# Matmuls that nobody reads, issued on TensorE where it waits in the mixer phase

## The chip, the cores and the metric

The kernel runs on the 8 cores of one Trainium2 chip. The cores exchange nothing here: each computes the whole first layer and then its own 256 tokens of the second. The metric is the time in microseconds of the slowest of the eight cores. Engines are named as in the profile: PE is TensorE (PEld its weight loads), DVE is VectorE, ACT is ScalarE, POOL is GpSimd, SP is the engine that issues transfers.

## The reference, cut to what matters

The input has 2048 tokens of 256 features. Layer 0 is a Mamba-2 mixer beside a sum of eight linear maps, layer 1 causal attention beside a mixture of 16 experts and a shared one.

```python
xn = _layernorm(x)
# mixer: z, xBC, dt = xn @ W_in.T ; xBC = silu(causal conv of 4 taps) ; dt = softplus(dt + dt_bias)
# chunked scan over xBC, dt ; y = y + x*D ; y = y*silu(z) ; rms norm ; y @ W_out.T
x = x + mixer(xn) + einsum('btd,rde->bte', xn, factors) / sqrt(8) + bias
xn = _layernorm(x)
x = x + attention(xn) + experts(xn)
```

The change adds nothing to this and takes nothing from it. It concerns the phase in which layer 0 is computed.

## The kernel before, in words

The program has two phases, `mixer_phase` (layer 0, all 2048 tokens on every core) and `own_phase` (layer 1, the core's own tokens). Every engine has one instruction stream, written out by hand, and streams wait for each other by counting semaphores. The phase of interest works on 16 chunks of 128 tokens (`NC`), in 4 blocks of 4 chunks (`NB`, `CH`). Products of float32 operands are made of three products of rounded parts (`mm3`, lines 103 to 105).

PE's stream in `mixer_phase` stands at lines 1142 to 1317. `ring(slot)` fills one of two banks of PSUM in turn and first waits until the slot two before was read. The kinds of slot are `tr` (transposes of the normalized tokens, L1157), `dt` (products with 8 columns), `ch` (six products of 512 columns for 128 channels ahead of the convolution), `z` (the same for the gate), `mix` (the linear maps, 264 columns), `cum` (sums of dt), `kv` and `tr2` (the second layer's keys, values and transposes). `segments(n, q)` makes half of chunk n's decay exponents (L1223 and L1225) for ACT's exponential (L680). `chunk_back(c)` holds the scan's products: L1244 (state), L1250 (diagonal block, 8 heads), L1255 (new state). `y_transposed(c)` transposes the gated result (L1261), which ACT and DVE take apart, and `projected(c)` multiplies it by the output weights.

Ahead of the loop over chunks PE has a prologue: the two `tr` slots of block 0, its `dt`, `ch`, `cum` and `z` slots, and `segments` and `chunk_front` for the first chunks. PE's first inputs come late: DVE normalizes four tiles (L811) once their statistics (L796) and POOL's inverse root (L462) are there. The second half of chunk 1's exponents, `segments(1, 1)`, waits for ACT to read the first half. In the loop, iteration c issues `chunk_back(c)`, then `y_transposed(c - 1)`, then three places of ring slots with `chunk_front(c + 1)`, `segments(c + 2, ...)` and `projected(c - 1)` between them. In iterations 2 and 6 the last slots are the two `tr` of the block after next.

DVE's stream begins with `first_stats`, `first_mean` and `first_norm`, goes on to `low_parts` (L815), `dt_front` (L862), some twenty small steps for dt, the convolution's taps (L839), `chunk_weights` (L927) and `first_norm(1)`.

`never` is a constant 128x128 bfloat16 mask and `ident_b` an identity of the same type. POOL builds both, and adds 11 to `masks_set` in all. `own_phase` already has a function of this kind, `keep_warm` at L1558, whose matmuls (L1561) are 256 columns wide and read by nobody.

Of the kernel before, what the change touches and what calls it, by code (L numbers as in the profile page):

```python
# [20 lines left out]
P = 128  # L21
# [7 lines left out]
BANK = 512  # L29
# [165 lines left out]


NC = T // P

STAGE_COLS = [XT * P, XT * P, ZDT, ZDT, BLK, BLK]
STAGE = [(KD * sum(STAGE_COLS[:n]), w) for n, w in enumerate(STAGE_COLS)]  # L200
STAGE_SIZE = KD * sum(STAGE_COLS)
LAST_STEP = NC + 3
PLACES = range(1, 4)
B_CB, B_XTR, B_SEG, B_YD, B_YO, B_ST, B_RING = 0, 1, 2, 3, 4, 5, 6


def wait(eng, sem, n):

    if n > 0:
        eng.wait_ge(sem, n)  # L210


def block_slots(b):

    return {"tr": [("tr", b, q) for q in range(HALVES)], "dt": [("dt", b, 0)], "mix": [("mix", b, t) for t in range(CH)],
            "ch": [("ch", b, k) for k in range(XT)], "cum": [("cum", b, 0)], "z": [("z", b, n) for n in range(CH)]}

BESIDE = {(NC - 4, 2): [("qp", 0)], (NC + 2, 2): [("qp", 1)]}  # L220
for n in range(KFILLS):
    BESIDE.setdefault((NC - 1 + (n + 4) // 6, (n + 4) % 6 // 2 + 1), []).append((("ka", "kd")[n % 2], n))
for g in range(HKV):
    BESIDE.setdefault((NC + 1, 1 + g // 2), []).append((("qa", "qd")[g % 2], g))

OWN_ROWS = {(NC - 1, 1): [0, 1, 2, 3], (NC - 1, 2): [4, 5, 6], (NC - 1, 3): [7], (NC, 1): [8, 9], (NC, 2): [10], (NC, 3): [11, 12],
            (NC + 1, 1): [13], (NC + 1, 3): [14], (NC + 2, 1): [15]}
OWN_BANKS = (B_SEG, B_CB)  # L230


def slots(c, place):

    b, j = c // CH + 1, c % CH
    out = []
    if place == 2 and 0 <= c - 3 < NC:
        out.append(("kv", c - 3, 0))

    out += {(0, 1): block_slots(0)["mix"] + block_slots(1)["tr"], (0, 2): block_slots(1)["mix"]}.get((c, place), [])  # L240
    if c < NC and b < NB:
        s = block_slots(b)
        out += {(0, 1): s["ch"][:1], (0, 2): s["ch"][1:2], (0, 3): s["ch"][2:3], (1, 1): s["cum"] + s["ch"][3:4], (1, 2): s["ch"][4:],
                (1, 3): s["z"][:1], (2, 1): s["z"][1:2], (2, 2): s["z"][2:3], (2, 3): s["z"][3:]}.get((j, place), [])
    if c < NC and b + 1 < NB:
        s = block_slots(b + 1)
        out += {(3, 1): s["mix"][:2], (3, 2): s["mix"][2:]}.get((j, place), [])
    out += [(kind, 0, n) for kind, n in BESIDE.get((c, place), [])]
    if place == 3 and 0 <= c - 2 < NC:
        out.append(("tr2", c - 2, 0))  # L250
    if place == 3 and j == 2 and c < NC and b + 1 < NB:
        out += block_slots(b + 1)["tr"]
    return out
# [26 lines left out]
def mixer_phase(nc, a, s):  # L280

    ctx = ExitStack()
    with ctx:
        def sb(name, shape, dt=F32):
            return ctx.enter_context(nc.sbuf_tensor(name, shape, dt))

        def sem(name):
            return ctx.enter_context(nc.semaphore(name))

        x, ident, psum = s.x, s.ident, s.psum  # L290
# [23 lines left out]
        never = sb("never", [P, P], BF16)  # L314
# [9 lines left out]
        def half_of(parts, q):  # L324
# [14 lines left out]
        dt, dA = sb("dt", [P, 2, CH * NH]), sb("dA", [P, CH, 4, NH])  # L339
# [28 lines left out]
        masks_set, zeroed, a_exp, a_ready, wo_scaled, fac_sum = (sem(n) for n in (  # L368
            "masks_set", "zeroed", "a_exp", "a_ready", "wo_scaled", "fac_sum"))
        w_hi_ready, zdt_lo_ready, xbc_lo_ready, out_lo_ready = sem("w_hi_ready"), sem("zdt_lo_ready"), sem("xbc_lo_ready"), sem("out_lo_ready")  # L370
        mix_hi_ready, bias_set = sem("mix_hi_ready"), sem("bias_set")
        stats_in, rstd_first, seg_in = sem("stats_in"), sem("rstd_first"), sem("seg_in")
# [6 lines left out]
        xn_hi, ring_act, xc_ready, dt_exp, l_ready, xd_ready, ss_ready, y_hi, xn2_hi, v_out, rope_hi = (sem(n) for n in (  # L379
            "xn_hi", "ring_act", "xc_ready", "dt_exp", "l_ready", "xd_ready", "ss_ready", "y_hi", "xn2_hi_ready", "v_out", "rope_hi"))  # L380
# [762 lines left out]
        def _(pe):  # L1143
            def ring(slot):
# [68 lines left out]
                        i = mm3(nc, bank[:, 0:KV], xn2T_hi[:, here], xn2T_lo[:, here], pw_hi[:, k, :], pw_lo[:, k, :], k == 0, k == KD - 1)  # L1213
                i.then_inc(ring_mm, 1)

            def segments(n, q):

                b, rows = n // CH, slice(n % CH * SEG_ROWS, (n % CH + 1) * SEG_ROWS)
                wait(pe, l_ready, 2 * n + q)
                pe.wait_ge(masks_set, 11)  # L1220
                pe.wait_ge(seg_ready, 2 * b + q + 1)
                pe.wait_ge(line_step, LINE_STEPS * (b + 1))
                nc.tensor.matmul(psum[:, B_SEG, :].rearrange("p (h l) -> p h l", h=NH // 2), s.ident_b[:],  # L1223
                                 never[:].unsqueeze(1).broadcast_to([P, NH // 2, P]), start=True, stop=False)
                nc.tensor.matmul(psum[:, B_SEG, :], seg_left[rows, b % 2, :], seg_right[rows, q * BANK:(q + 1) * BANK],  # L1225
                                 start=False, stop=True).then_inc(seg_mm, 1)
# [12 lines left out]
            def chunk_back(c):  # L1239
                b, tok = c // CH, slice(c % CH * P, (c % CH + 1) * P)  # L1240

                wait(pe, state_ready, c)
                wait(pe, y_lo, c - 1)
                nc.tensor.matmul(psum[:, B_YO, :], cT[:, b % 2, tok], state[:], start=True, stop=True).then_inc(yoff_mm, 1)  # L1244
                pe.wait_ge(m_ready, c + 1)
                pe.wait_ge(xdt_ready, c + 1)
                wait(pe, own_in, c)
                for h in range(NH):
                    here = slice(h * HD, (h + 1) * HD)
                    i = nc.tensor.matmul(psum[:, B_YD, here], lmat[:, c % 2, h * P:(h + 1) * P], xdt[:, here], start=True, stop=True)  # L1250
                i.then_inc(ydiag_mm, 1)
                pe.wait_ge(xw_ready, c + 1)
                pe.wait_ge(cb_ready, c + 1)
                wait(pe, x_done, c - 1)
                nc.tensor.matmul(psum[0:NS, B_ST, :], btok[:], xw, start=True, stop=True).then_inc(state_mm, 1)  # L1255

            def y_transposed(c):
                pe.wait_ge(y_ready, c + 1)
                pe.wait_ge(yoff_in, min(c + 2, NC))
                for k in range(KI):  # L1260
                    i = nc.tensor.transpose(psum[:, B_YO, k * P:(k + 1) * P], zs[:, c // CH % 2, c % CH, k * P:(k + 1) * P], ident[:])  # L1261
                i.then_inc(ytr_mm, 1)

            def projected(c):
                pe.wait_ge(out_lo_ready, 3)
                pe.wait_ge(y_lo, c + 1)
                pe.wait_ge(state_ready, min(c + 2, NC))
                for k in range(KI):
                    i = mm3(nc, psum[:, B_ST, 0:D], yT_hi[:, k, :], yT_lo[:, k, :], wo_hi[:, k, :], wo_lo[:, k, :], k == 0, k == KI - 1)
                i.then_inc(out_mm, 1)  # L1270

            def own_rows(tiles):

                for t in tiles:
                    half, j = divmod(t, KEYS // P)
                    pe.wait_ge(x_done, t + 1)
                    i = nc.tensor.matmul(psum[:, OWN_BANKS[half], 0:D], s.pick[:, PICK_AT - j * OQ:PICK_AT - j * OQ + P], x[:, t, :],
                                         start=j == 0, stop=j == KEYS // P - 1)
                    if j == KEYS // P - 1:
                        i.then_inc(own_mm, 1)  # L1280

            pe.wait_ge(s.ident_ready, 1)
            first = block_slots(0)
            for slot in first["tr"] + first["dt"]:
                ring(slot)
            pe.wait_ge(masks_set, 11)
            for slot in first["ch"] + first["cum"] + first["z"][:2]:
                ring(slot)
            segments(0, 0)
# [1 line left out]
            ring(first["z"][2])  # L1291
            segments(0, 1)
            ring(first["z"][3])
            for q in range(2):
                segments(1, q)
            for c in range(LAST_STEP):
                if c < NC:
                    chunk_back(c)
                if 0 <= c - 1 < NC:
                    y_transposed(c - 1)  # L1300
                for slot in slots(c, 1):
                    ring(slot)
                own_rows(OWN_ROWS.get((c, 1), []))
                if c + 1 < NC:
                    chunk_front(c + 1)
                if c + 2 < NC:
                    segments(c + 2, 0)
                for slot in slots(c, 2):
                    ring(slot)
                own_rows(OWN_ROWS.get((c, 2), []))  # L1310
                if 0 <= c - 1 < NC:
                    projected(c - 1)
                own_rows(OWN_ROWS.get((c, 3), []))
                if c + 2 < NC:
                    segments(c + 2, 1)
                for slot in slots(c, 3):
                    ring(slot)


# [754 lines left out]
```

## Time and profile before

| | |
|---|---|
| median of 3 runs | 515.02 us (514.22 to 516.84) |
| the profiled execution: its own time | 515.76 us |
| its span, slowest core (core 0) | 514.0 us |
| spans of the eight cores | 506.9 to 514.0 us |
| mean granted TensorE clock, core 0 | 0.911 of full |
| PE busy, DVE busy | 88%, 68% of the span |

The profile is that of one execution, and the rows below are of its slowest core, core 0, unless another is named. What lies between span and time is 1.8 us. The mixer phase fills the span up to about 335 us. The clock column gives the rate granted to PE as a share of 2.4 GHz, so 0.50 is 1.2 GHz. It reads 1.00 until the first recorded change of the clock, whatever the clock then was, so ahead of that the spacing of the matmuls has to be read instead.

### The profile page before, as it was taken

The numbers are of one execution on the slowest core, as the hardware profiler recorded it, in microseconds if no ns is written. First come the engines' busy times: TensorE is split into PE (matmuls) and PEld (weight loads), VectorE is DVE, ScalarE is ACT, GpSimd is POOL, SyncE is SP. The second block draws the span as 40 slices with busy tenths as digits, with TensorE's granted clock in tenths as the row PEclk, the third lists the DMA queues.
The fourth block names the chain that finished last, engine by engine and source line by source line (L and its number), as shares of the span: only waits on it lengthen the run. The fifth ranks groups of instructions, "written<-read, shape, count | busy, mean of one in ns | idle before, by whom it ended". The sixth has DMA issues, their size and how long they took to land. (4 is left out here: it accounts for less than half of the span.)

```text
span 514.0 us, 9011 instructions; the slowest of 8 cores (506.9 to 514.0 us)
## 1 busy us (share of the span) xinstructions
PE 451.3 (88%) x3146; PEld 331.3 (64%) x3146; DVE 347.3 (68%) x720; ACT 248.6 (48%) x588; POOL 223.3 (43%) x254
## 2 busy tenths in 40 slices
PE   0696198879899988999879988999999999999996
PEld 0574066656587765777657767865667777777774
DVE  1797844798469896798866667535876666666543
ACT  2167213355636638465383434322545555555553
POOL 5207512275325752457536566313323344544430
PEclk9998658998689998899895889997999999999999
DMA  6540000000000000000000000003211222222000
GB/s 206 169 141 14 1 0 1 0 1 2 0 1 2 1 1 0 1 1 1 2 0 0 3 0 1 1 0 113 63 33 33 76 78 65 72 82 65 32 3 22
DMA packets 8782, 16.54 MB, mean 32 GB/s; under 512 B 2081, under 2 KB 5026, under 8 KB 8482
## 3 DMA queue, kind: packets, MB, share of 16 engines
q1 hardware_dynamic: 7728, 15.93, 9.9%
q8 instruction: 26, 0.43, 0.4%
q10 hardware_dynamic: 1010, 0.03, 0.1%
q14 instruction: 18, 0.15, 0.1%
HBM read 15.70 MB, written 0.26 MB: 31 GB/s over the span
## 5 line engine op out<-in xcount | busy, mean ns | idle before, releaser
L1868 DVE TENSOR_REDUCE part_max<-psum 128x1 f32<-128x512 f32 (+1 forms) x80 | 49.3, 632 | 30.9 <-PE psum L1596 23.5
L1758 ACT ACTIVATE probs<-psum 128x512 f32<-128x512 f32 (+1 forms) x80 | 44.3, 553 | 47.6 <-PE psum L1621 27.4
L1531 POOL TENSOR_TENSOR ex_lo<-ex_raw,ex_hi 128x768 fp32r<-128x768 f32 x22 | 41.1, 1867 | 46.9 <-ACT ex_hi L1730 46.9
L839 DVE SCALAR_TENSOR_TENSOR conv<-pre,conv_w,conv 128x512 f32<-128x512 f32 x60 | 52.0, 920 | 0.2
L500 POOL TENSOR_TENSOR scan<-scan,decay 128x512 f32<-128x512 f32 x16 | 30.4, 1901 | 34.5 <-DVE scan L920 34.5
L1250 PEld LDWEIGHTS psum<-scan 128*128 128x128 f32 x256 | 38.2, 228 | 9.9 <-issue 9.9
L103 PE MATMUL psum<-stage 128*128 128x512 f32 (+1 forms) x80 | 36.2, 452 | 3.3 <-DVE stage L815 3.0
L694 ACT ACTIVATE yT_hi<-psum 128x512 fp32r<-128x512 f32 x16 | 9.5, 596 | 58.5 <-PE psum L1261 58.5
L1250 PE MATMUL psum<-scan 128*128 128x64 f32 x256 | 37.0, 308 | 0.0
L510 POOL TENSOR_TENSOR yv<-yv,scan 128x512 f32<-128x512 f32 x16 | 20.4, 1274 | 37.3 <-DVE scan L939 37.1
L1635 PE MATMUL psum<-probs,values 128*32 128x128 f32 (+3 forms) x768 | 34.9, 256 | 0.0
L104 PE MATMUL psum<-stage 128*128 128x512 f32 (+1 forms) x80 | 32.9, 411 | 0.0
L1548 POOL TENSOR_TENSOR h_lo<-gated,h_hi 128x256 fp32r<-128x256 f32 x22 | 16.2, 735 | 38.2 <-ACT h_hi L1806 38.2
L105 PE MATMUL psum<-stage 128*128 128x512 f32 (+1 forms) x80 | 32.8, 409 | 0.0
L680 ACT ACTIVATE scan<-psum 128x512 f32<-128x512 f32 x32 | 19.2, 600 | 24.5 <-PE psum L1225 24.4
L524 POOL TENSOR_TENSOR var<-mv,eps 128x1 f32<-128x1 f32 x16 | 3.0, 190 | 61.1 <-DVE mv L966 61.0
L103 PE MATMUL psum<-xo_hi,ex_hi 128*128 128x256 f32 x88 | 29.1, 331 | 0.0
L688 ACT ACTIVATE scan<-psum,d_skip 128x64 f32<-128x64 f32 x128 | 27.8, 337 | 2.0 <-DVE scan L920 2.0
L1223 PE MATMUL psum<-never,ident_b 128*128 128x512 bf16 x32 | 13.0, 408 | 15.9 <-ACT scan L680 11.6
L1255 PE MATMUL psum<-scan,btok 128*64 128x512 f32 x32 | 21.5, 760 | 5.7 <-DVE x L958 5.7
L1635 PEld LDWEIGHTS psum<-probs,values 128*32 128x32 f32 x768 | 16.2, 108 | 15.9 <-issue 12.8
L1157 PE MATMUL psum<-ident,xn 128*128 128x128 f32 x32 | 7.8, 397 | 20.7 <-DVE xn L811 16.1
(296 smaller groups left out, 1383.3 us busy)
## 6 DMA issues: line engine op xcount, KB each, us to landing
ex_raw<-in_experts SPq DMA_DIRECT2D x22, 384.0 KB, 3.1
x<-in_u SPq DMA_DIRECT2D x4, 512.0 KB, 9.6
zs<-in_factors SPq DMA_DIRECT2D x1, 1024.0 KB, 6.3
xc<-in_factors SPq DMA_DIRECT2D x1, 1024.0 KB, 9.8
xc<-in_w_xbc SPq DMA_DIRECT2D x1, 640.0 KB, 10.1
zs<-in_w_zdt SPq DMA_DIRECT2D x1, 520.0 KB, 9.0
k_parts<-in_w_out SPq DMA_DIRECT2D x1, 512.0 KB, 10.6
k_parts<-in_w_own SPq DMA_DIRECT2D x1, 274.0 KB, 8.1
```

The source lines that it names most:

```text
L103: nc.tensor.matmul(out, w_hi, m_hi, start=first, stop=False)
L104: nc.tensor.matmul(out, w_hi, m_lo, start=False, stop=False)
L105: return nc.tensor.matmul(out, w_lo, m_hi, start=False, stop=last)
L500: nc.gpsimd.tensor_tensor(heads_of(xw), heads_of(xdt), decay[:, b % 2, 1, heads_at(n)].unsqueeze(2).broadcast_to([P, NH, HD]), ALU.mult).t ...
L688: i = nc.scalar.activation(xd[n % 2][:, here], psum[:, B_XTR, here], ACT.Copy, scale=d_skip[:, h:h + 1])
L839: nc.vector.scalar_tensor_tensor(conv[:, n, :], pre[:, n, w:w + BLK], conv_w[:, n, w:w + 1], conv[:, n, :], ALU.mult, ALU.add).then_inc(co ...
L1250: i = nc.tensor.matmul(psum[:, B_YD, here], lmat[:, c % 2, h * P:(h + 1) * P], xdt[:, here], start=True, stop=True)
L1255: nc.tensor.matmul(psum[0:NS, B_ST, :], btok[:], xw, start=True, stop=True).then_inc(state_mm, 1)
L1531: nc.gpsimd.tensor_tensor(w_lo[:, e % WRING, :], w_raw[:, e % RAWS, :], w_hi[:, e % WRING, :].bitcast(F32), ALU.subtract).then_inc(w_lo_re ...
L1635: i = nc.tensor.matmul(psum[head * OW:(head + 1) * OW, B_PV, P - w // GQ:P], vst[:, g, j, :], pr[:, :, head, :], start=j == 0, stop=j == ( ...
L1758: nc.scalar.activation(probs[:, n % PRING, 0:w], psum[:, B_S + n % 2, 0:w], ACT.Exp, scale=float(DH) ** -0.5).then_inc(prob_ready, 1)
L1868: nc.vector.tensor_reduce(part_max[:, p % 2, sp % SPH, first // BANK:first // BANK + 1], psum[:, MAX_BANKS[u], 0:w], AX, ALU.max).then_inc ...
```

## The change

PE gets a function `keep_warm(n, bank)`, which issues n matmuls of 512 bfloat16 columns from constants into a bank of PSUM that no one reads before it is written again. It is called at these places of PE's stream:

- in the prologue, 9 at once, 5 after DVE's first statistics, 5 after POOL's first inverse roots, 5 between the two `tr` slots and 6 behind them (30 in all), with the wait for `masks_set` moved to the very front;
- 26 between `segments(1, 0)` and `segments(1, 1)`;
- 2 in each of the iterations 1 to 15, between `chunk_back(c)` and `y_transposed(c - 1)`, behind a wait for `xd_ready`, since they write the bank from which ACT reads `xd`;
- 5 and 3 ahead of the two `tr` slots in iterations 2 and 6, behind a wait for `own_in`.

That is 30 + 26 + 30 + 16 = 102 matmuls. No other engine's stream changes.

```diff
+WARM_FIRST, WARM_Y, WARM_TR = 26, 2, (5, 3)
...
+            def keep_warm(n, bank):
+
+                for _ in range(n):
+                    nc.tensor.matmul(psum[:, bank, :].rearrange("p (h l) -> p h l", h=BANK // P), s.ident_b[:],
+                                     never[:].unsqueeze(1).broadcast_to([P, BANK // P, P]), start=True, stop=True)
...
             pe.wait_ge(s.ident_ready, 1)
+            pe.wait_ge(masks_set, 11)
             first = block_slots(0)
-            for slot in first["tr"] + first["dt"]:
+            keep_warm(9, B_YD)
+            pe.wait_ge(stats_in, 1)
+            keep_warm(5, B_YD)
+            pe.wait_ge(rstd_first, 2)
+            keep_warm(5, B_YD)
+            ring(first["tr"][0])
+            keep_warm(5, B_YD)
+            ring(first["tr"][1])
+            keep_warm(6, B_YD)
+            for slot in first["dt"]:
                 ring(slot)
-            pe.wait_ge(masks_set, 11)
...
-            for q in range(2):
-                segments(1, q)
+            segments(1, 0)
+            keep_warm(WARM_FIRST, B_YD)
+            segments(1, 1)
             for c in range(LAST_STEP):
                 if c < NC:
                     chunk_back(c)
+                if 0 < c < NC:
+                    pe.wait_ge(xd_ready, c + 1)
+                    keep_warm(WARM_Y, B_XTR)
                 if 0 <= c - 1 < NC:
                     y_transposed(c - 1)
...
                 for slot in slots(c, 3):
+                    if slot[0] == "tr":
+                        pe.wait_ge(own_in, c + 1)
+                        keep_warm(WARM_TR[slot[2]], B_YD)
                     ring(slot)
```

PE's stream at its very start, as the difference of the two programs (L1222 is the new matmul, L1157 and L1160 are the same transposes before and now, and the lines with 128x8 begin the `dt` slot):

```order
-L1142 UNCONDITIONAL_BRANCH
-L1157 MATMUL psum<-ident,xn 128x128 x8
+L1145 UNCONDITIONAL_BRANCH
+L1222 MATMUL psum<-never,ident_b 128x512 x19
+L1160 MATMUL psum<-ident,xn 128x128 x4
+L1222 MATMUL psum<-never,ident_b 128x512 x5
+L1160 MATMUL psum<-ident,xn 128x128 x4
+L1222 MATMUL psum<-never,ident_b 128x512 x6
 L103 MATMUL psum<-stage 128x8
 L104 MATMUL psum<-stage 128x8
```

The eight transposes are parted, and 19, 5 and 6 of the new matmuls stand before, between and behind the halves.

PE's stream at the end of the prologue and the start of the loop, before:

```order
L1223 MATMUL psum<-never,ident_b 128x512
L1225 MATMUL psum<-seg_right,seg_left 128x512
L1223 MATMUL psum<-never,ident_b 128x512
L1225 MATMUL psum<-seg_right,seg_left 128x512
L1244 MATMUL psum<-state,cT 128x512
L1250 MATMUL psum<-scan 128x64 x8
L1255 MATMUL psum<-scan,btok 64x512
```

and now (L1232 and L1234 are the former L1223 and L1225, L1253 to L1264 the former L1244 to L1255):

```order
L1234 MATMUL psum<-seg_right,seg_left 128x512
L1222 MATMUL psum<-never,ident_b 128x512 x26
L1232 MATMUL psum<-never,ident_b 128x512
L1234 MATMUL psum<-seg_right,seg_left 128x512
L1253 MATMUL psum<-state,cT 128x512
L1259 MATMUL psum<-scan 128x64 x8
L1264 MATMUL psum<-scan,btok 64x512
```

The 26 stand between the two halves of chunk 1's exponents. Iteration 0 of the loop, which follows, has none.

PE's stream from the end of iteration 2 into iteration 3, before (L1193 and L1194 are a `tr2` slot, L1261 is `y_transposed`, L1163 begins a `mix` slot):

```order
L1193 MATMUL psum<-ident,xn 128x128
L1194 MATMUL psum<-pick,xn 128x16
L1157 MATMUL psum<-ident,xn 128x128 x8
L1244 MATMUL psum<-state,cT 128x512
L1250 MATMUL psum<-scan 128x64 x8
L1255 MATMUL psum<-scan,btok 64x512
L1261 MATMUL psum<-ident,zs 128x128 x4
L1163 MATMUL psum<-bias_rows,ones 128x264
```

and now:

```order
L1222 MATMUL psum<-never,ident_b 128x512 x5
L1160 MATMUL psum<-ident,xn 128x128 x4
L1222 MATMUL psum<-never,ident_b 128x512 x3
L1160 MATMUL psum<-ident,xn 128x128 x4
L1253 MATMUL psum<-state,cT 128x512
L1259 MATMUL psum<-scan 128x64 x8
L1264 MATMUL psum<-scan,btok 64x512
L1222 MATMUL psum<-never,ident_b 128x512 x2
L1270 MATMUL psum<-ident,zs 128x128 x4
L1166 MATMUL psum<-bias_rows,ones 128x264
```

The 5 and 3 stand ahead of the halves of the transposes, and 2 between the chunk's last product and the transposes of its predecessor's result, as in each of the iterations 1 to 15.

## Rows read from the trace of the kernel before

**Rows 1.** The page: granted clock in tenths, in 40 slices of 12.85 us.

```profile
PEclk9998658998689998899895889997999999999999
```

**Rows 2.** Spans and mean granted clock of the slowest and the fastest core.

```profile
core 0: 514.0 us, clock 0.911
core 4: 506.9 us, clock 0.927
```

**Rows 3.** Stretches: busy time of PE, PEld, DVE, ACT, POOL; clock; DMA.

```profile
54.00:55.00 1.00, 0.00 (x0) 0.00 (x0) 1.00 (x1) 0.00 (x0) 1.00 (x1) 0.65 0.00 0
70.00:80.00 10.00, 10.00 (x33) 7.30 (x32) 2.25 (x5) 0.00 (x0) 2.53 (x2) 0.50 0.00 0
81.00:82.00 1.00, 0.38 (x2) 0.00 (x0) 0.69 (x1) 0.74 (x2) 0.00 (x0) 0.70 0.00 0
160.00:170.00 10.00, 10.00 (x62) 7.65 (x60) 9.13 (x16) 5.50 (x17) 4.54 (x7) 1.00 0.01 2
...
196.00:328.00 132.00, 122.00 (x660) 92.50 (x660) 94.76 (x185) 66.92 (x185) 74.20 (x96) 0.87 0.00 1
```

**Rows 4.** PE's waits over the whole span: total, times, longest (one of them).

```profile
PE psum L1261 <- DVE yv L935: 3.1, 3, 1.7
```

**Rows 5.** PE, prologue, in order of time: start, duration, what.

```profile
19.81 0.35 PE L103 MATMUL psum<-stage 128*128 128x8 f32 x1 [1.50 <-DVE stage L815]
...
24.92 0.77 PE L103 MATMUL psum<-stage 128*128 128x512 f32 x1
...
29.76 0.63 PE L105 MATMUL psum<-stage 128*128 128x512 f32 x1
...
30.53 0.39 PE L104 MATMUL psum<-stage 128*128 128x512 f32 x1
...
31.46 0.39 PE L105 MATMUL psum<-stage 128*128 128x512 f32 x1
```

**Rows 6.** DVE, prologue, in order of time.

```profile
25.17 0.19 DVE L862 TENSOR_TENSOR dt_raw<-psum,dt_bias 128x32 f32<-128x32 f32 x1 [2.82 <-PE psum L105]
...
30.80 10.44 DVE L839 SCALAR_TENSOR_TENSOR conv<-pre,conv_w,conv 128x512 f32<-128x512 f32 x15
...
49.43 4.08 DVE L927 TENSOR_TENSOR scan<-scan,cb 128x1024 f32<-128x1024 f32 x1 [2.77 <-ACT scan L680]
53.43 5.86 DVE L811 TENSOR_SCALAR xn<-x,mv,rstd 128x256 f32<-128x256 f32 x4
```

**Rows 7.** PE, the last of the prologue and the first of the loop.

```profile
43.34 0.38 PE L1223 MATMUL psum<-never,ident_b 128*128 128x512 bf16 x1 [4.25 <-POOL seg_right L489]
...
50.50 0.49 PE L1225 MATMUL psum<-seg_right,seg_left 32*128 32x512 f32 x1
62.60 0.61 PE L1223 MATMUL psum<-never,ident_b 128*128 128x512 bf16 x1 [11.61 <-ACT scan L680]
...
82.88 0.47 PE L103 MATMUL psum<-stage 128*128 128x512 f32 x1 [1.50 <-DVE stage L815]
```

**Rows 8.** PE, from iteration 2 into 3, and the same place at iteration 7.

```profile
128.99 0.77 PE L1157 MATMUL psum<-ident,xn 128*128 128x128 f32 x4 [1.32 <-ACT z_tanh L625]
130.73 1.11 PE L1157 MATMUL psum<-ident,xn 128*128 128x128 f32 x4 [0.97 <-DVE xn2T_lo L977]
131.64 1.91 PE L1244 MATMUL psum<-state,cT 128*128 128x512 f32 x2
...
142.10 0.39 PE L1232 MATMUL psum<-cT,bT 128*128 128x128 f32 x2
...
198.87 1.91 PE L1244 MATMUL psum<-state,cT 128*128 128x512 f32 x2
...
206.62 0.39 PE L1232 MATMUL psum<-cT,bT 128*128 128x128 f32 x2
```

**Rows 9.** PE in `own_phase`: the unread matmuls that are there already.

```profile
351.74 2.77 PE L1561 MATMUL psum<-mask_q,ident_b 128*128 128x256 bf16 x12
...
355.84 1.05 PE L1561 MATMUL psum<-mask_q,ident_b 128*128 128x256 bf16 x8
```

## The prediction

> **What bounds the kernel now.** I read the clock first. On the page it is below full in about half of the slices up to 335 us and nearly full after [rows 1], so there is something to gain in the mixer phase alone. The mean of core 0, 0.911, says that (1 - 0.911) x 2 x 514.0 = 91 us passed at 1.2 GHz instead of 2.4. Next, what such time is worth. Core 4 did the same work with (1 - 0.927) x 2 x 506.9 = 74 us at half clock and was 7.1 us shorter [rows 2]: 7.1 / 17.5 = 0.41 us for each microsecond at half clock. If none were left, 91 x 0.41 = 37 us would be gained; that is the ceiling, not the forecast.
>
> Then who holds whom. At full clock, from 160 to 170 us, PE is busy for 10.00 of 10 us and DVE for 9.13 [rows 3]: in the steady part PE itself sets the pace, and DVE would stand close behind it. At half clock, from 70 to 80 us, PE is again busy for all of it and DVE for only 2.25 [rows 3]. So anything added to PE in the steady part costs its whole length, and a faster clock is worth most where it is now low.
>
> Last, why the clock falls. After 51.0 us PE has nothing until 62.60 [rows 7], and in the slice from 54 to 55 us the mean clock is 0.65, so it fell at about 54.3, some 3.3 us after PE's last matmul. It came back at about 81.4 us (0.70 in the slice from 81 to 82), after 19 us of work that leave PE busy all the time [rows 3]. Work does not always lift it.
>
> **The change part by part.** What one new matmul costs: the nearest ones, 256 columns wide in the same type, follow each other every 2.77 / 12, about 0.21 us (the last one's tail taken off), at half clock and every 0.11 us at full [rows 9]. Those of 512 columns should then take 0.43 and 0.22 us.
>
> *The prologue, 30 matmuls.* The first are issued when the masks are there, and ahead of its first transposes PE has no other work. 9 take 3.9 us at half clock, the next groups of 5 take 2.1 us each. The five between the halves of `tr` may delay the second half by up to 0.6 us if the clock is still low, which the next steps can bear, since from there on I count only the gain. In the trace the first products of 8 columns start at 19.81 and the first of 512 at 24.92, so 24 of them took 5.1 us, 0.213 each. The 12 from 24.92 to 29.76 stand 0.44 apart, those from 30.53 to 31.46 stand 0.23 apart [rows 5]. So the clock was low until about 30.2 us. If it is high by 19.8, the 24 narrow ones should take half, 2.5 us less. DVE waited 2.82 us for exactly these, starts dt at 25.17 and is then occupied without a gap through the 10.44 us of taps from 30.80 [rows 6], so the 2.5 us pass down DVE's chain. The faster wide products gain nothing beyond, as the taps already wait for nothing. But PE's idle time ahead of 43.34, now 4.25 us [rows 7], grows by the 12 x 0.2 of the faster wide products to some 6.6 us. The clock, which now falls at about 44, will fall before that work begins, and `chunk_weights` at 49.43, which waits for an exponential behind it [rows 6], loses about 0.5 us. Sum: -2.0 us, with bounds 0 and -4.9 (both gains of 2.5 and 12 x 0.2 on the path).
>
> *The 26.* PE reaches them at about 51.0 - 2.0 = 49.0 us. Before the change the clock was full there, as it fell only near 54.3 [rows 3], and after some 7 us of work (43.34 to 50.50 [rows 7]) it should be full again. At full clock 26 take 5.7 us. They end near 54.7, while DVE's `chunk_weights` (4.08) and `first_norm` (5.86) [rows 6] let PE go on only at 62.6 - 2.0 = 60.6. That leaves 5.9 us without work, longer than the 3.3 us after which the clock fell before. I expect it to fall again, only later, and the work up to 82.88 us to run at half clock as now. Value 0; if it did stay, 19 us of half clock x 0.41 is about 8 us (bounds 5, if waits on DVE take over half-way, and 10, half of the 20.3 us from 62.60 to 82.88 [rows 7]). They delay nothing, as all 5.7 us lie in the 11.6 us wait.
>
> *The 5 and 3 before `tr`, twice.* PE waits 1.32 us before the first half and 0.97 before the second [rows 8]; 5 x 0.22 = 1.1 and 3 x 0.22 = 0.66 fit. Nothing follows in the queue that would be ready sooner. The clock is low in iteration 3, where the way from L1244 to L1232 takes 10.46 us, and at iteration 7 it takes 7.75 with L1244 as slow at its start (1.91 in both) [rows 8]. At full clock it must be between 10.46 / 2 = 5.2 and 7.75. I take 6.6 near the middle: 3.9 + 1.1 = 5.0 us gained, with bounds 2.7 and 7.7.
>
> *The 2 in each of 15 iterations.* They stand where PE goes on at once: L1261 has waited only 3 times, 3.1 us in total [rows 4]. Those three are covered, and I allow one more for waits further on. The other 11 lie in PE's own stream in the part that PE paces, 11 x 0.45 = +5.0 us (0.45 with the change of weights). Bounds: 15 x 0.45 = 6.8, and 2.5 if DVE, at 9.13 of 10, hides half. The wait for `xd_ready` costs nothing, since the products before need later data of the same chain. In return they thicken PE's work behind L1250, where dips follow. From 196 to 328 us the mean clock is 0.87 [rows 3], which is 0.13 x 2 x 132 = 34 us at half clock. Some 3 of them belong to iteration 7 above; of the other 31 I let a quarter go, a choice that no row decides: 7.7 x 0.41 = 3.2, of which I keep 2.9 for the extra length of the pairs at half clock, -2.9 us. Bounds: 0, and three quarters, -9.
>
> **Sum.** -2.0 + 0 - 5.0 + 5.0 - 2.9 = -4.9 us. Made against the profiled 515.76 us (514.0 and 1.8 around it) this is 510.9. That execution lies 0.7 us above the median of 515.02, from which it gives **510.1 us**.
>
> A rule of the Trainium skill speaks against the change, so I hold it to the rows. Where PE is densest, from 160 to 170 us on all of its 10 us, the granted clock is 1.00 [rows 3], and no stretch that I read shows a lasting value between 0.5 and 1. By "TensorE: Matmul & The Clock Gate", Part 1, a peak-current limiter takes a die to 13/16 of the clock once three of its cores run dense matmuls. By that rule more matmuls on all cores would slow the others, and this trace does not show it.
>
> **The rivals.** (1) The 26 keep the clock up until `segments(1, 1)`, because the idle rest ends in time. For it: only 6 us remain of 11.6. Against it: the fall came after 3.3. It gives 510.1 - 8 = 502 us. (2) The pairs cost and prevent nothing: without the -2.9 and with the full +6.8 the sum is -0.2, so 514.8 us. For it: PE is full in the steady part and the clock there is already 1.00. (3) Slower: the pairs delay every `y_transposed`, and with it ACT's and DVE's next steps, by 0.45 us in all 15 iterations, while the `tr` groups do not hold the clock. Then +6.8 stands against -2.0, 519.8 us. It decides once the dips that both kinds of group prevent save less than 6.8 - 2.0 = 4.8 us. (4) The unread matmuls do not count for the clock at all. Against it: in `own_phase` 12 of them at half clock are followed by 8 at full [rows 9]. With only the pairs' cost left it gives 515.0 + 6.8 = 521.8 us. (5) The denser work lets the clock of all cores sink below full for long. At 0.41 us per half-clock microsecond, a fifth less clock over 50 us costs 50 x 0.4 x 0.41 = 8 us, on top of 510.1: 518 us.
>
> **How the numbers follow.** Forecast 0.50, rival 1 0.17, rival 2 0.19, rival 3 0.09, rival 4 0.03, rival 5 0.02. The forecast's own range, from its terms moved about halfway to their bounds, is 505.5 to 513. The range over the cases takes in rival 1 and rival 2 and a little of the slower ones, 501 to 516.8. About 0.5%, 2.6 us, is what a measurement of this kernel can tell from no change. Under 512.4 us lie rival 1 and most of the forecast, 0.64; within, rival 2 and the forecast's rest, 0.24; above 517.6 the others, 0.12.
>
> **What would show it.** The `dt` slot's 24 products 0.11 us apart and DVE's L862 near 22.6 us instead of 25.17 show the prologue right. The clock row near 60 us and the length of the way from `segments(1, 1)` to the first `ch` products after it (20.3 us now) decide on the 26: about 20 again by my forecast, about 12 by rival 1. The way from `chunk_back(3)` to the next L1232, 10.46 us now, should be near 6.6 + 0.45. In the stretch that is now 151 to 180 us an iteration should grow by 0.45 us, and if it does not, DVE paces there and rival 2 and 3 fall. The forecast is wrong above all if the clock survives the wait before `segments(1, 1)`, or if the pairs prevent more dips than a quarter.

## The result, and the profile after

| | before | after |
|---|---|---|
| median | 515.5 us (514.22 to 516.84, 4 runs) | 509.95 us (508.20 to 510.73, 4 runs) |
| profiled execution: time, slowest span | 515.76, 514.0 us | 508.20, 506.5 us |
| mean of its eight spans | 511.0 us | 502.1 us |
| ratio of the times | | 0.9884, interval 0.9859 to 0.9909 |

The change makes the kernel 1.2% faster. The forecast was 510.1 us. Ratios, and the mean spans used below, are made from undisturbed executions on one chip, without those in which one die was slower at a lower clock or that took over 1.5% longer than the kernel's fastest (28 of 88 for the twelve kernels below, 1 of 45 for the kernel before that ran beside them), so a ratio need not equal the quotient of two medians over all of them.

Since single dips of the clock fall differently on the eight cores, I read several cores. The fastest and the slowest core after the change, each with its mean clock:

```profile
core 5: 499.4 us, clock 0.953
core 6: 506.5 us, clock 0.934
```

The page of core 6, 40 slices of 12.66 us, granted clock in tenths, and all 102 unread matmuls as one group (busy us and mean ns of one, then PE's idle time ahead of them):

```profile
PEclk9797879979999999999976959997999999999999
...
L1222 PE MATMUL psum<-never,ident_b 128*128 128x512 bf16 x102 | 30.6, 429 | 7.6 <-POOL ident_b L473 5.6
```

Against [rows 1] the digits of slices 10 to 20, 114 to 253 us, are now all 9. Low places are left at the start, up to slice 9, and from 253 to about 310 us. The first two places of the change, in the order of time on core 6 (start, duration, what, and in brackets what PE waited for):

```profile
20.08 0.24 PE L103 MATMUL psum<-stage 128*128 128x8 f32 x1 [0.49 <-DVE stage L818]
...
22.64 0.25 PE L105 MATMUL psum<-stage 128*128 128x8 f32 x1
22.75 0.62 PE L103 MATMUL psum<-stage 128*128 128x512 f32 x1
...
49.61 5.79 PE L1222 MATMUL psum<-never,ident_b 128*128 128x512 bf16 x26
60.25 0.42 PE L1232 MATMUL psum<-never,ident_b 128*128 128x512 bf16 x1 [4.85 <-ACT scan L683]
```

The 24 narrow products stand 0.11 us apart instead of 0.213 [rows 5]. The 26 take 5.79 us, and behind them PE still waits 4.85 us. DVE on the same core takes dt over at 23.00 (25.17 on core 0 before) and starts the taps at 28.63 (30.80) [rows 6]; over all eight cores the taps start at 28.5 us on average instead of 30.1:

```profile
23.00 0.19 DVE L865 TENSOR_TENSOR dt_raw<-psum,dt_bias 128x32 f32<-128x32 f32 x1 [0.38 <-PE psum L105]
...
28.63 10.24 DVE L842 SCALAR_TENSOR_TENSOR conv<-pre,conv_w,conv 128x512 f32<-128x512 f32 x15
```

What the clock did on core 6 (from and to; length; busy PE, PEld, DVE, ACT, POOL; granted clock; DMA share and rate):

```profile
22.00:23.00 1.00, 1.00 (x9) 1.00 (x10) 0.62 (x3) 0.00 (x0) 0.00 (x0) 0.97 1.09 385
25.00:26.00 1.00, 1.00 (x4) 0.81 (x3) 0.86 (x5) 0.46 (x1) 0.00 (x0) 0.50 0.97 164
...
58.00:59.00 1.00, 0.00 (x0) 0.00 (x0) 0.39 (x2) 1.00 (x3) 0.00 (x0) 1.00 0.00 0
60.00:61.00 1.00, 0.75 (x2) 0.38 (x2) 0.43 (x1) 0.20 (x1) 0.00 (x0) 0.74 0.00 0
62.00:70.00 8.00, 8.00 (x25) 5.19 (x24) 4.30 (x7) 1.90 (x5) 2.32 (x2) 0.50 0.00 0
70.00:71.00 1.00, 1.00 (x6) 0.63 (x4) 0.22 (x1) 0.00 (x0) 0.22 (x1) 0.64 0.00 0
...
61.30:88.60 27.30, 25.71 (x114) 18.40 (x114) 13.79 (x36) 9.34 (x23) 5.50 (x4) 0.83 0.00 1
126.90:141.90 15.00, 14.55 (x92) 10.82 (x90) 9.17 (x26) 10.82 (x23) 6.13 (x6) 1.00 0.00 1
```

After the 26 the clock is still full at 58 to 59 us, falls at about 60.5, just as PE starts again, and returns at 70.7. This low stretch, which reaches into iteration 0 (L1253 of chunk 0 to L1253 of chunk 1, the row from 61.3), lasts 10.2 us on cores 0 and 6 and 17 to 20.5 us on the others. Iteration 3, the last row, is at full clock throughout and takes 15.0 us instead of 20.0.

### The profile page after: what moved, and what is told of

Read it like the earlier page. It is cut to its first block and busy times, and to the rows that moved or that the text cites. A ratio compares the mean times of both kernels' runs of the same rounds, so it can differ in the third digit from the quotient of the medians.

```text
span 506.5 us, 9214 instructions; the slowest of 8 cores (499.4 to 506.5 us)
## 1 busy us (share of the span) xinstructions
PE 463.1 (91%) x3248; PEld 328.1 (65%) x3248; DVE 345.7 (68%) x720; ACT 249.0 (49%) x588; POOL 223.4 (44%) x254
## 3 DMA queue, kind: packets, MB, share of 16 engines
q1 hardware_dynamic: 7728, 15.93, 10.2%
## 5 line engine op out<-in xcount | busy, mean ns | idle before, releaser
L1259 PEld LDWEIGHTS psum<-scan 128*128 128x128 f32 x256 | 36.2, 218 | 9.3 <-issue 9.3
L1222 PE MATMUL psum<-never,ident_b 128*128 128x512 bf16 x102 | 30.6, 429 | 7.6 <-POOL ident_b L473 5.6
L103 PE MATMUL psum<-stage 128*128 128x512 f32 (+1 forms) x80 | 34.7, 434 | 2.2 <-DVE stage L818 2.0
L1259 PE MATMUL psum<-scan 128*128 128x64 f32 x256 | 35.2, 298 | 0.0
L104 PE MATMUL psum<-stage 128*128 128x512 f32 (+1 forms) x80 | 31.9, 399 | 0.0
L105 PE MATMUL psum<-stage 128*128 128x512 f32 (+1 forms) x80 | 31.6, 396 | 0.0
L1222 PEld LDWEIGHTS psum<-never,ident_b 128*128 128x128 bf16 x102 | 9.1, 106 | 31.6 <-issue 23.4
L1264 PE MATMUL psum<-scan,btok 128*64 128x512 f32 x32 | 20.6, 732 | 5.8 <-DVE x L961 5.8
## 6 DMA issues: line engine op xcount, KB each, us to landing
xc<-in_factors SPq DMA_DIRECT2D x1, 1024.0 KB, 10.4
```

The source lines that it names most:

```text
L103: nc.tensor.matmul(out, w_hi, m_hi, start=first, stop=False)
L104: nc.tensor.matmul(out, w_hi, m_lo, start=False, stop=False)
L105: return nc.tensor.matmul(out, w_lo, m_hi, start=False, stop=last)
L1222: nc.tensor.matmul(psum[:, bank, :].rearrange("p (h l) -> p h l", h=BANK // P), s.ident_b[:], never[:].unsqueeze(1).broadcast_to([P, BANK ...
```

## The experiments

Twelve kernels. An edit is shown against the changed kernel. "Half clock" is the recorded time at a granted clock of 0.50 in the profiled execution, as a mean over the cores, and "mean span" the mean over the eight cores and the undisturbed timed executions, 502.0 us for the changed kernel (kernel 5; its single executions have 500.4 to 504.8).

**1. Without the 26.**

```diff
-WARM_FIRST, WARM_Y, WARM_TR = 26, 2, (5, 3)
+WARM_FIRST, WARM_Y, WARM_TR = 0, 2, (5, 3)
```

> The changed kernel without the 26 matmuls between segments(1, 0) and segments(1, 1); all else stays. Forecast's theory (the clock falls again before PE goes on, so they hold nothing): no change against the changed kernel, ratio to before 0.988, some 510 us, and the half-clock stretch from about 54 us to the first ch products after it ends at the same time as with them. Rival (falling later they let the clock come back sooner, as the trace of cores 0 and 6 seems to say, 27 us from iteration 0 to 1 instead of 30.5): 1.5 to 3.5 us slower, ratio 0.991 to 0.995.

Measured: 0.9849 (0.9784 to 0.9914), mean span 501.9 us against 502.0: no difference from the changed kernel shows. The 26 are worth nothing here; kernel 6 shows that it is because they end too early.

**2. Without the pairs.**

```diff
-                if 0 < c < NC:
-                    pe.wait_ge(xd_ready, c + 1)
-                    keep_warm(WARM_Y, B_XTR)
```

> The changed kernel without the pairs in iterations 1 to 15. Forecast's theory (+5.0 us of PE time against 2.9 us of dips prevented): 2.1 us faster than the changed kernel, ratio to before 0.984; iterations 5 and 6 shorter by 0.45 us each. Rival A (the pairs cost their full length and prevent nothing): 6.8 us faster, 0.975. Rival B (they pay for themselves by the dips they prevent in iterations 8 to 15): 1 to 4 us slower, 0.990 to 0.996, with more time at half clock after 190 us.

Measured: 0.9845 (0.9785 to 0.9904), mean span 500.1 us. The pairs cost a net 1.9 us of mean span (502.0 - 500.1), near the forecast of 2.1. But the two ratios' intervals overlap, and so do the single executions (499.3 to 501.4 us here), so this net is not clear of the scatter; kernel 11 shows it better. The two parts are not as forecast. Taken from the mean clocks of the same executions, as (1 - clock) x 2 x span, the time at half clock is 57.1 us a core with the pairs and 59.8 without them. They prevent 2.7 us of it, worth 1.1 us at the rate of 0.41. In the profiled executions they take dips of 3.4 us out of iterations 6, 7 and 10 of some cores, while iteration 14 has 8.5 us at half clock a core with them and 5.1 without. And full-clock iterations of the two kernels differ in only some places: 14.8 against 14.4 us in iterations 5 and 9, but 19.0 and 19.0 in 6, 15.0 and 15.0 in 7.

**3. Without the groups ahead of `tr`.**

```diff
                 for slot in slots(c, 3):
-                    if slot[0] == "tr":
-                        pe.wait_ge(own_in, c + 1)
-                        keep_warm(WARM_TR[slot[2]], B_YD)
                     ring(slot)
```

> The changed kernel without the groups of 5 and 3 ahead of the tr slots. Forecast's theory: the clock falls again near 127 us for 10 us and near 193 us for 3.4 us, 5.0 us slower than the changed kernel, ratio to before 0.998, bounds 0.993 and 1.003. Rival (the pair in iteration 3 alone lifts the clock sooner than before the change): 2 to 3 us slower, 0.993.

Measured: 0.9981 (0.9943 to 1.0019). Without these 16 matmuls the whole change is not distinguishable from none. Iteration 3 on core 2, columns as above:

```profile
126.60:145.50 18.90, 18.46 (x91) 13.04 (x89) 9.36 (x24) 10.84 (x22) 5.84 (x5) 0.78 0.00 1
```

It takes 18.9 us with a mean clock of 0.78: 10.2 us at half clock are back, on six of eight cores, and 3.4 us near 192 us on all. This is the part that carries the gain. Part of it lies far behind the groups: iteration 12 has a dip and takes 15.2 us or more on seven cores here. In the changed kernel it dips on two cores and takes 10.4 us on five.

**4. Without the 30 of the prologue**, the stream up to `dt` as before.

```diff
-            pe.wait_ge(masks_set, 11)
             first = block_slots(0)
-            keep_warm(9, B_YD)
...
-            keep_warm(6, B_YD)
-            for slot in first["dt"]:
+            for slot in first["tr"] + first["dt"]:
                 ring(slot)
+            pe.wait_ge(masks_set, 11)
```

> The changed kernel without the 30 matmuls of the prologue. Forecast's theory: DVE starts dt 2.5 us later, 2.0 us of it reach the end, ratio to before 0.992. Rival (the gain is lost before iteration 0, because the clock is low behind it): no change, 0.988.

Measured: 0.9881 (0.9821 to 0.9942), mean span 503.9 us against 502.0. The 1.9 us of the spans agree with the taps, which start at 29.9 us on average here and at 28.5 with the 30. The ratio can't tell them from nothing, and the single executions overlap (502.5 to 505.6 us here).

**5. The changed kernel again**, on the chip of the next three.

> The changed kernel once more, beside the three kernels of the same call, so that they can be compared on one chip. Every theory: ratio to before 0.988, 0.984 to 0.992.

Measured: 0.9877 (0.9831 to 0.9923), mean span 502.0 us.

**6. 48 instead of the 26.**

```diff
-WARM_FIRST, WARM_Y, WARM_TR = 26, 2, (5, 3)
+WARM_FIRST, WARM_Y, WARM_TR = 48, 2, (5, 3)
```

> The changed kernel with 48 matmuls instead of 26 between segments(1, 0) and segments(1, 1). At 0.22 us each they last 10.7 us and fill the wait. Forecast's theory (the 26 hold nothing only because they end some 5 us too early): the clock stays at 1.00 through iteration 0, from there to the first ch products it takes about 12 us instead of 20, 8 us faster than the changed kernel, ratio to before 0.973. Rival (the work of iteration 0 is too thin to keep a clock that is up): it falls some microseconds later, gain 0 to 3 us, 0.983 to 0.988.

Measured: 0.9785 (0.9749 to 0.9821), mean span 495.4 us. PE on core 6, then its iteration 0 as a stretch (two views of this kernel):

```profile
49.41 10.53 PE L1222 MATMUL psum<-never,ident_b 128*128 128x512 bf16 x48
61.12 0.39 PE L1232 MATMUL psum<-never,ident_b 128*128 128x512 bf16 x1 [1.18 <-ACT scan L683]
```

```profile
61.90:84.90 23.00, 21.40 (x114) 15.63 (x114) 13.51 (x37) 9.34 (x23) 5.51 (x4) 1.00 0.00 1
```

The group fills the wait but for 1.18 us. Iteration 0 starts no later for it, at 61.4 us on average over the cores against 61.2 in the changed kernel, and runs at full clock on all eight: 23.0 us instead of 27.3 on core 6. The gain over the changed kernel on the same chip is 0.9877 - 0.9785, 4.7 us; the mean span falls by 6.6 us. My 8 us for rival 1 was too high, since it counted 19 us at half clock where the changed kernel has 16.1 a core in iteration 0, and 16.1 x 0.41 = 6.6. By the mean clocks of the executions that the spans are from, the time at half clock fell from 57.1 to 39.2 us a core, so a microsecond of it was worth 6.6 / 17.9 = 0.37 us.

**7. 48, without the pairs.** Both edits above.

> 48 matmuls as in the kernel before it, and no pairs in iterations 1 to 15. If both effects add: a further 1.5 to 2.5 us, ratio to before 0.969. Rival (without the pairs the dips in the later iterations come back in every core): as the one with 48 and pairs, 0.973, or slower.

Measured: 0.9752 (0.9699 to 0.9805), not told apart from kernel 6. Five cores now dip in iteration 1, where none of the changed kernel or of kernel 6 did. So the pairs had kept it away; without the pairs but with the 26 (kernel 2) two cores dip there. Core 0, iteration 1:

```profile
83.70:101.70 18.00, 16.30 (x75) 12.61 (x74) 13.16 (x22) 8.31 (x24) 8.07 (x8) 0.81 0.01 1
```

**8. Narrow ones ahead of `tr`.** 10 and 6 matmuls of 8 columns instead of 5 and 3 of 512.

```diff
-                        keep_warm(WARM_TR[slot[2]], B_YD)
+                        for _ in range(WARM_TR[slot[2]] * 2):
+                            nc.tensor.matmul(psum[:, B_YD, 0:NH], s.ident_b[:], never[:, 0:NH], start=True, stop=True)
```

> The changed kernel with the 5 and 3 matmuls of 512 columns ahead of the tr slots in iterations 2 and 6 replaced by 10 and 6 of 8 columns, which take about the same time (0.11 us each). If the engine being busy with matmuls were enough for the clock: as the changed kernel, 0.988. If it is the columns that count, as the slow dt slot in the prologue suggests (5 us of matmuls of 8 columns, and the clock falls): as without the groups, 0.998, with 10 us at half clock near 127 us.

Measured: 1.0038 (1.0010 to 1.0066). Core 0, the ten and the first `tr` half, then its iteration 3:

```profile
124.60 0.39 PE L1342 MATMUL psum<-never,ident_b 128*128 128x8 bf16 x10
126.08 1.03 PE L1160 MATMUL psum<-ident,xn 128*128 128x128 f32 x4 [1.08 <-ACT z_tanh L628]
```

```profile
128.70:147.40 18.70, 18.27 (x92) 12.92 (x90) 9.37 (x24) 10.88 (x22) 5.83 (x5) 0.79 0.00 0
```

The ten occupy PE for 0.39 us and leave 1.08 of wait. In the changed kernel the five wide ones occupy it for 1.24 and leave 0.24 (core 6):

```profile
123.15 1.24 PE L1222 MATMUL psum<-never,ident_b 128*128 128x512 bf16 x5
124.63 0.66 PE L1160 MATMUL psum<-ident,xn 128*128 128x128 f32 x4 [0.24 <-ACT z_tanh L628]
```

The dip is back on this core and two others, and that of about 190 us on all eight. The number of instructions in the gap is not what matters, then. The expectation took the narrow ones to be 0.11 us each, as in the `dt` slot; they follow each other every 0.04 us. So this kernel hardly fills the wait, and whether narrow matmuls that do fill it would hold the clock is not shown.

**9. 48, and of the pairs only that of iteration 1.**

```diff
-                if 0 < c < NC:
+                if c == 1:
```

> 48 matmuls ahead of segments(1, 1), and of the 15 pairs only the one in iteration 1. If the pairs' worth lies in iteration 1 alone (without them most cores fell there, near 90 us, and with them none did) and the others only cost their length: 1 to 2 us faster than with 48 and all pairs, ratio to before 0.975. Rival (the later pairs pay for themselves): 0.979 or slower.

Measured: 0.9714 (0.9658 to 0.9770), mean span 493.1 us. Iterations 1 and 2 on core 3:

```profile
83.80:98.60 14.80, 13.65 (x77) 9.98 (x76) 13.05 (x22) 8.29 (x24) 8.07 (x8) 1.00 0.01 2
...
98.60:121.30 22.70, 18.28 (x88) 12.15 (x87) 19.67 (x33) 9.13 (x24) 12.70 (x16) 0.85 0.00 1
```

One pair keeps iteration 1 free of dips, 14.8 us instead of 18.0. Iteration 2 shows the next target: PE is busy for 18.28 of 22.70 us, DVE for 19.67, and 6.8 us pass at half clock.

**10. The same, with groups only where PE waits.** 14, 3 and 6 behind the diagonal block of chunks 2, 6 and 10, ahead of L1264, which waits for DVE; 10 ahead of `chunk_front(12)`; 7 ahead of each `tr2` slot of iterations 13 and 14.

```diff
                 i.then_inc(ydiag_mm, 1)
+                if c in (2, 6, 10):
+                    pe.wait_ge(xd_ready, c + 1)
+                    keep_warm({2: 14, 6: 3, 10: 6}[c], B_XTR)
...
+                if c == 11:
+                    pe.wait_ge(own_in, c + 1)
+                    keep_warm(10, B_YD)
...
+                    if slot[0] == "tr2" and c in (13, 14):
+                        pe.wait_ge(own_in, c + 1)
+                        keep_warm(7, B_YD)
```

> As the one with 48 and the pair in iteration 1, and new groups at the places where the changed kernel still waits and falls: 14, 3 and 6 ahead of L1264 in iterations 2, 6 and 10, 10 ahead of chunk_front(12), 7 ahead of tr2 in iterations 13 and 14, each shorter than the wait that stood there. Theory (a fall is prevented by filling the wait ahead of it, and is worth 0.41 us for each microsecond at half clock): some 25 of the 30 us at half clock between 100 and 335 us go, 8 to 10 us faster, ratio to before 0.957. Rival (DVE paces once PE is faster): half of it, 0.967.

Measured: **0.9498 (0.9446 to 0.9550)**, median 491.51 us, mean span 484.7 us. It beats both kernels. Half clock is 22.5 us a core. Fastest and slowest core, and the clock row of the slowest core's page:

```profile
core 3: 481.0 us, clock 0.983
...
core 5: 486.7 us, clock 0.973
...
PEclk9896999999999999999999999989999999999998
```

Stretches of core 3: iteration 2, iteration 11, iterations 12 to 14:

```profile
96.20:117.20 21.00, 19.11 (x102) 12.19 (x102) 19.67 (x33) 9.12 (x24) 12.78 (x16) 1.00 0.00 1
...
240.20:252.40 12.20, 11.70 (x73) 7.82 (x71) 8.36 (x16) 11.62 (x27) 6.95 (x9) 1.00 0.00 0
252.40:284.40 32.00, 30.46 (x195) 21.94 (x194) 26.57 (x49) 14.56 (x52) 26.27 (x35) 1.00 0.00 2
```

The 14 hold the clock in iteration 2 (21.0 us instead of 22.7 in kernel 9) although DVE is busy for the same 19.67. Iteration 11 takes 12.2 us; on core 6 of the changed kernel it takes 15.5, and 12 to 14 take 41.3:

```profile
250.30:265.80 15.50, 13.23 (x64) 9.63 (x63) 11.47 (x20) 12.13 (x27) 10.12 (x14) 0.76 0.00 1
265.80:307.10 41.30, 37.86 (x186) 27.48 (x186) 23.76 (x45) 14.10 (x51) 22.99 (x29) 0.76 0.00 1
```

**11. Kernel 10 with all 15 pairs.**

> The same groups at the waits and all 15 pairs. Theory (with the waits filled the pairs have nothing left to prevent and cost their length where PE paces): 1.5 to 2 us slower than without them, 0.960. Rival (they still cover a dip that depends on when it comes): equal or faster.

Measured: 0.9517 (0.9474 to 0.9560), mean span 486.7 us; the ratio is not told apart from that of kernel 10, the mean span is 2.0 us longer. Here the pairs' cost stands bare, since both kernels are nearly always at full clock. From the first L1253 to the last `y_transposed` core 1 needs 240.13 us and core 4 of kernel 10 238.26, both without a dip between. So 14 pairs cost 1.9 us. The spans agree: every execution of kernel 11 (485.9 to 487.6 us) lies above every one of kernel 10 (484.3 to 485.4). Iteration 5 on core 1, and then on core 3 of kernel 10:

```profile
145.90:160.70 14.80, 14.80 (x90) 11.34 (x89) 11.98 (x21) 8.71 (x26) 9.46 (x10) 1.00 0.01 2
```

```profile
146.50:160.80 14.30, 14.30 (x86) 11.03 (x86) 11.88 (x21) 8.59 (x26) 9.46 (x10) 1.00 0.01 2
```

Where PE is busy for the whole iteration, a pair costs about its length. Iterations 5, 9, 13 and 14 grow by 0.4 us each, those from 1 to 12 besides 5 and 9 by nothing. In each of those PE of kernel 10 is idle for some 0.5 us or more anyway (core 4); in 13 it grows although PE has 0.6.

**12. Transposes ahead of `tr`.** 10 and 6 float32 transposes of 128 columns instead of 5 and 3 matmuls of 512.

```diff
-                        keep_warm(WARM_TR[slot[2]], B_YD)
+                        for n in range(WARM_TR[slot[2]] * 2):
+                            nc.tensor.transpose(psum[:, B_YD, n % 4 * P:(n % 4 + 1) * P], ident[:], ident[:])
```

> The changed kernel with the 5 and 3 bfloat16 matmuls ahead of the tr slots replaced by 10 and 6 float32 transposes of 128 columns, about 0.11 us each at full clock, so as long as before. If transposes do not count for the clock, as the Trainium skill says: as without the groups, ratio to before 0.998. If they count by the time they take the array: as the changed kernel, 0.988.

Measured: 0.9840 (0.9795 to 0.9885), apart from the 0.9981 without any group. Core 0, the ten and the first `tr` half, and its iteration 3:

```profile
122.98 1.29 PE L1342 MATMUL psum<-ident 128*128 128x128 f32 x10
124.46 0.66 PE L1160 MATMUL psum<-ident,xn 128*128 128x128 f32 x4 [0.19 <-ACT z_tanh L628]
```

```profile
126.70:141.70 15.00, 14.55 (x92) 10.82 (x90) 9.17 (x25) 10.77 (x22) 6.17 (x6) 1.00 0.00 0
```

The 10.2 us at half clock are gone on every core; core 7 alone has 3.4 us late in iteration 3, as core 5 of the changed kernel has. The Trainium skill ("TensorE: Matmul & The Clock Gate", Part 4, on the transpose mode) says that transposes do not count as PE being busy for the clock. By that rule this kernel would have run as kernel 3 did. The transposes of this kernel, as they are issued here, hold the clock as the other matmuls do.

## Why the prediction was right, and where not

**What bounds the kernel.** Right, and the rate of 0.41 us for a microsecond of half clock nearly held. Kernel 6 against the changed kernel gave 0.37, and kernel 10 against kernel 9, by the mean clocks again (41.3 us of half clock a core, then 20.1), gave (493.1 - 484.7) / 21.2 = 0.40. That PE sets the pace of the steady part holds only for some iterations, as the pairs show below.

**The prologue, -2.0.** About right in size, by the chain that was forecast: 24 narrow products at full clock, dt at 23.0 us, taps 1.6 us earlier on average. Kernel 4 puts the whole term at 1.9 us of mean span; its ratio leaves it open. That the clock falls again behind the last of them was not foreseen: it is 0.97 at 22 to 23 us and 0.50 at 25 to 26, although PE is busy in both. It costs little, as DVE is then already past dt.

**The 26, 0.** Right, and for the reason given. The trace shows the full clock before them, 5.79 us of work, 4.85 us of wait and a fall just as PE starts again. The way from L1232 to the first `ch` products, forecast at about 20 again, takes 18.8 to 20.3 us on six cores. On cores 0 and 6 it takes 16.9, so there the later fall did let the clock come back sooner, which the forecast had not. Kernel 1 shows that they are worth nothing, kernel 6 that enough of them would have been worth 5 to 7 us. Rival 1 failed on the length of the group, not on its mechanism.

**The groups ahead of `tr`, -5.0.** Right: kernel 3 loses 0.9981 - 0.9884, 5.0 us (in mean span 509.0 - 502.0, 7.0 us). The mechanism is the forecast one, and in mean span the term was 2 us larger than forecast. The way from L1253 to L1241 (the former L1244 to L1232) in iteration 3 takes 7.05 us instead of 10.46 [rows 8], and the same in iteration 7 instead of 7.75 (core 6, iteration 3):

```profile
126.87 1.02 PE L1253 MATMUL psum<-state,cT 128*128 128x512 f32 x2
...
133.92 0.39 PE L1241 MATMUL psum<-cT,bT 128*128 128x128 f32 x2
```

That is the 6.6 + 0.45 forecast; since the 6.6 was picked near the middle of 5.2 and 7.75, such exactness is luck. Kernel 12 shows that other work of the same length in the wait does as well, and kernel 8 that instructions too short to fill it do not. But a part is given back: iteration 3 saves 5.0 us and iteration 7 2.2, and the next ones grow, iteration 4 from 13.5 to 14.3 and iteration 8 from 13.6 to 14.9. Iteration 8 on core 0 of the changed kernel, and what PE waited for in it (us, times, longest):

```profile
205.90:220.80 14.90, 14.17 (x83) 10.40 (x81) 13.80 (x32) 8.22 (x25) 7.02 (x8) 1.00 0.01 2
```

```profile
PE psum L1270 <- DVE yv L938: 0.7, 1, 0.7
```

DVE is busy for 13.80 of 14.90 us there, where before it was for 12.62 of 13.60. PE, no longer delayed in iteration 7, arrives while DVE is still at work, so the faster clock is partly lost to DVE. It is not the pair: without it (kernel 2) iteration 8 takes the same 14.9 us on the four cores that have no dip just before.

**The pairs, +5.0 and -2.9.** Here two terms were mis-sized, and their errors nearly cancelled. The +5.0 stood on 11 pairs in PE's own stream. Kernels 10 and 11 put 14 of them at 1.9 us at full clock: a pair costs its length in iterations such as 5 (14.8 against 14.4) and nothing where PE waits anyway. The step that failed is reading the one dense stretch of 160 to 170 us [rows 3] as the whole steady part, and the three waits of PE for DVE ahead of `y_transposed` [rows 4] as what would be left after the change. On cores 0, 1 and 4 of kernel 10 PE waits there six or seven times, 5.0 to 6.2 us, and with all the pairs 3.0 us. The bound of 2.5, half hidden behind DVE, was nearer. The -2.9 stood on a quarter of 31 us of half clock, a choice without a row; kernel 2 shows 2.7 us, worth 1.1. The sum of the two was +2.1 and came out at +1.9 in mean span (kernel 2, within the scatter), so the forecast was carried partly by luck. The parts as measured, +1.9 and -1.1, make only +0.8; what the pairs cost in the changed kernel itself, where the waits are not filled, was not measured apart.

**The sum.** In mean span the terms taken out singly are -1.9, 0, -7.0 and +1.9, together -7.0, and the whole change is 509.2 - 502.0 = 7.2 us on the chip of kernel 5. The forecast had -4.9 by the same steps, for the slowest core, whose ratio of 0.9884 is 6 us.

**The rivals.** Rival 4, that unread matmuls do not count for the clock, fell with kernel 3. Rival 2 (the pairs prevent nothing) was nearer than the forecast on what they prevent, 2.7 us of half clock, but not on their cost. Rival 3 would have needed the `tr` groups to fail. Rival 5 did not come true here: in the dense stretch of core 6 after the change the granted clock is 1.00.

```profile
160.00:170.00 10.00, 10.00 (x60) 8.03 (x61) 7.61 (x12) 6.94 (x20) 7.11 (x6) 1.00 0.01 2
```

But its state exists. In the profiled execution of kernel 9, cores 0 and 1 were granted 0.81 for 139 us between 26 and 186 us, and so were cores 6 and 7 in that of kernel 7. Core 0 of kernel 9, and then core 3 of the same execution, in iteration 0:

```profile
61.60:88.80 27.20, 25.70 (x114) 18.94 (x114) 14.07 (x39) 9.58 (x24) 5.52 (x4) 0.77 0.00 1
...
160.00:170.00 10.00, 10.00 (x54) 7.54 (x52) 5.66 (x14) 3.99 (x10) 4.00 (x6) 0.81 0.00 0
```

```profile
60.70:83.80 23.10, 21.50 (x115) 15.71 (x115) 13.57 (x37) 9.42 (x24) 5.52 (x4) 1.00 0.00 1
```

The same iteration takes 27.2 us instead of 23.1; 3.4 us of it were at half clock, which makes the mean 0.77. The 13/16 that the Trainium skill names ("TensorE: Matmul & The Clock Gate", Part 1) is that value of 0.81. These rows agree with the page on the value and not on its reach: two cores of a die had it while the other two, with the same work, did not, and in the profiled executions of the densest kernels, 10 and 11, no core had it. Two executions of kernel 10 that were not profiled had cores 4 and 5 at a mean clock of 0.92 to 0.93 beside six cores at 0.97 to 0.99, so rival 5 is not ruled out for all executions. When I weighed the rule against the trace of before alone, I had one execution without it.

**What stays open.** Why the clock falls a second time behind `dt` was not tested alone. Nor was each group of kernel 10 taken out singly, so what they gain over kernel 9 (0.9714 - 0.9498, 11 us of 515.4, and 8.4 us of mean span) is shown for all together. Whether narrow matmuls in a number that fills the wait would hold the clock is open too. And what brings the 0.81 in some executions, and whether the unread matmuls make it more frequent, was not tried.

## What to carry to other kernels

Find each fall of the clock and the wait of PE around it or just ahead of it, and put unread wide matmuls into that wait, as many as end about when the awaited operand arrives. A group that ended 4.85 us early was worth nothing here, and one placed where PE never waits costs its own length. Before putting a price on it, check iteration by iteration which engine sets the pace, because the gain at one place is partly taken back by the next engine.

## What the runs showed of the hardware

- Ten matmuls of 8 columns took 0.39 us and left 1.08 us of the wait, and the dip stayed on three cores; five of 512 left 0.24 us, and it was gone on all (1.0038 against 0.9877 on the same chip).
- Ten float32 transposes of 128 columns took 1.29 us of the same wait, left 0.19 us, and held the clock as well (0.9840).
- Two cores of a die can be granted 0.81 for 139 us while all the others, with the same work, stand at 1.00 (kernels 7 and 9).
- Work that fills PE completely does not always lift the clock: from 62 to 70 us PE was busy for 8.00 of 8 us at 0.50 (core 6, changed kernel).
- Which dips appear depends on groups far away. Without the 16 matmuls of iterations 2 and 6 seven cores dip in iteration 12, with them two; with iteration 0 at full clock and no pairs five cores dip in iteration 1 (kernel 7), with the pairs none (kernel 6). Such places have to be found anew after each step.
